# Three waves of expert tiles (13, 8, 18) instead of two (17, 22) in an attention and mixture-of-experts kernel

## What was changed

Two waves become three: 13 tiles out of the first five pairs, 8 more out of the first seven, 18 out of all. The first table is computed in the last full period of attention. The choice of pair `LAST - 1` (A and B) goes ahead of the last `spread(Z)`; the first tiles' transposes and up-projections go between the last sequence's scores and weighting. All tables lie in `p7`, the bank that already holds VectorE's small operands of the routing, and the output projection of Z gets `p7` too. It is computed ahead of the second table. Row and result transfers on GpSimd are gated by the count of finished up-projections (`behind_up`). Tiles 1 and 3 join the even ones below 14 whose relu is ScalarE's alone. The core of the diff:

```diff
-    EARLY = NP - 2
-    WAVE = EARLY * PT - (E - 1)
-    LENGTH = (WAVE, TILES - WAVE)
+    EARLY = (NP - 3, NP - 1)
+    START = [0] + [pairs * PT - (E - 1) for pairs in EARLY]
+    LENGTH = [end - start for start, end in zip(START, START[1:] + [TILES])]
@@ banks
-        projected = [... for bank in (av, p5)]
+        projected = [... for bank in (av, p5, p7)]
-            return projected[0 if b < NB - TAIL else 1]
+            return projected[0 if b < NB - TAIL else 1 if b < Z else 2]
-            bank, at = (av, NTK * DE) if k < EARLY - 1 else (p6, 0) if k < EARLY else (p7, NTK * DE)
+            bank, at = (av, NTK * DE) if k < LAST - 2 else (p6, 0) if k == LAST - 2 else (p5, NTK * DE) if k < LAST else (p7, NTK * DE)
@@ relu
-            return t % 2 == 0 and t < WAVE - 3
+            return t in (1, 3) or t % 2 == 0 and t < 14
@@ SyncE
+            FIRST, SECOND, THIRD = START
             e = experts(sp, 0)
-            row = loaded(sp, row_i[0][0:1, 0:WAVE], E * REGION)
-            for t in range(2):
+            for t in range(W1):
                 load_w1(t, e[t])
-            sp.wait_ge(rows_out[0], 16 * EARLY * PT)
-            for t in range(WAVE):
+            row = loaded(sp, row_i[0][0:1, 0:LENGTH[0]], E * REGION)
+            sp.wait_ge(rows_out[0], 16 * EARLY[0] * PT)
+            for t in range(SECOND):
                 load_rows(t, row[t])
-                if t in (1, 2, 4, 6):
-                    load_w1(t // 2 + 2, e[t // 2 + 2])
...
+            row = row + loaded(sp, row_i[1][0:1, 0:LENGTH[1]], E * REGION)
+            load_w1(SECOND - 1, e[SECOND - 1])
+            sp.wait_ge(rows_out[1], 16 * (EARLY[1] - EARLY[0]) * PT)
+            for t in range(SECOND, THIRD):
+                load_rows(t, row[t])
+            for t in range(SECOND, THIRD):
+                load_w1(t, e[t])
@@ ScalarE
-            place_v(Z)
-            for u in range(NU):
-                square(Z, u)
...
+            place_v(Z)
             e = experts(act, 0)
+            square(Z, 0)
             normalise(0)
             normalise(1)
+            square(Z, 1)
             copy_xwT(0)
             copy_xwT(1)
             normalise(2)
+            square(Z, 2)
+            exponent(LAST - 1)
@@ GpSimd
+            early_y(0, e[0])
+            pool.wait_ge(av_done, NB)
             scatter(NB - 5, [0])
...
+            behind_up(4)
+            scatter(B, [0])
+            send_result(0)
+            behind_up(5)
+            scatter(B, [1])
             norm2_root(LAST)
...
+            for t in range(3, 8):
+                send_result(t)
+            scatter(C, [0])
+            behind_up(11)
...
+            for t in range(8, TILES):
+                if t < 27:
+                    behind_up(14 + 5 * (t - 8) // 6)
                 send_result(t)
@@ VectorE, in the last full period
+                if p == PERIODS[-1]:
+                    first_counts(table)
+                    tiles_before(table)
                 if tail is not None:
                     residual(tail)
                     norm2_stats(tail)
                 if new is not None:
                     part_k(new)
+                if p == PERIODS[-1]:
+                    tiles_passed(table)
+                    tiles_packed(table)
+                    table_done(table, 0, tile_row)
@@ VectorE, behind gate_x(Z)
-            first_counts(first)
-            tiles_before(first)
-            tiles_passed(first)
-            tiles_packed(first)
-            table_done(first, 0, tile_row)
             residual(B)
             norm2_stats(B)
             spread(C)
             divide(C)
-            first_left(first)
+            e = experts(dve, 0)
+            route_logits(LAST - 1)
             residual(C)
             norm2_stats(C)
+            route_ahead(LAST - 1)
+            route_best(LAST - 1)
+            route_sum(LAST - 1)
+            route_score(LAST - 1)
+            route_onehot(LAST - 1)
             spread(Z)
+            route_place(LAST - 1)
+            route_taken(LAST - 1)
+            route_rows(LAST - 1)
             divide(Z)
@@ VectorE, pieces behind tile t
+                if t == 3:
                     residual(Z)
                     norm2_stats(Z)
+                if t == 4:
+                    later_counts(table, 1)
+                    tiles_before(table)
...
@@ TensorE
             project_o(B)
             weigh_second(C)
-            score(Z, 1)
-            score(Z, 2)
-            weigh_first(Z)
-            project_o(C)
-            weigh_second(Z)
...
+            score(Z, 1)
             e = experts(pe, 0)
-            pe.wait_ge(left_ready, 1)
             transpose_xw(0)
             transpose_xw(1)
-            for t in range(TILES):
+            weigh_unit0(Z)
+            score(Z, 2)
+            project_o(C)
+            pe.wait_ge(masked, NU * Z + 2)
+            weigh_piece(Z, 1, *both[0])
+            transpose_xw(2)
+            go_up(0)
+            go_up(1)
+            weigh_second(Z)
+            transpose_xw(3)
+            for t in range(2, TILES):
                 go_up(t)
-                if t == 1:
+                if t == 2:
+                    prefix(LAST - 1)
+                if t == 4:
                     project_o(Z)
-                if t == 4:
-                    prefix(LAST - 1)
+                if t == 10:
+                    prefix(LAST)
```

More of the change, by code:

```diff
@@ L174, in attention_moe_kernel @@
         passed = sb("passed", [1, WIDE, E])
-        row_i = [sb(f"row_i{w}", [1, WIDE], i32) for w in range(2)]
-        expert_i = [sb(f"expert_i{w}", [1, WORDS], i32) for w in range(2)]
+        row_i = [sb(f"row_i{w}", [1, WIDE], i32) for w in range(3)]
+        expert_i = [sb(f"expert_i{w}", [1, WORDS], i32) for w in range(3)]
         upto_w = sb("upto_w", [1, E + 1])
@@ L195, in attention_moe_kernel @@
         values_in = [bank[:, 0:NK * VW].rearrange("p (c d) -> p c d", c=NK) for bank in (av, p5)]
-        projected = [bank[:, 0:NTK * DE].rearrange("p (j d) -> p j d", j=NTK) for bank in (av, p5)]
+        projected = [bank[:, 0:NTK * DE].rearrange("p (j d) -> p j d", j=NTK) for bank in (av, p5, p7)]
         def output_bank(b):
-            return projected[0 if b < NB - TAIL else 1]
+            return projected[0 if b < NB - TAIL else 1 if b < Z else 2]
         den, rden = [p7[:, 448 + 32 * i:480 + 32 * i].rearrange("p (n r) -> p n r", r=2) for i in range(2)]
@@ L310, in attention_moe_kernel @@
         slots_ready = sem("slots_ready")
-        rows_out = [sem(f"rows_out{w}") for w in range(2)]
+        rows_out = [sem(f"rows_out{w}") for w in range(3)]
         table_step = sem("table_step")
         left_ready = sem("left_ready")
-        table_ready = [sem(f"table_ready{w}") for w in range(2)]
+        table_ready = [sem(f"table_ready{w}") for w in range(3)]
         xr_in = [sem(f"xr_in{i}") for i in range(XR)]
@@ L450, in load_rows @@
                 sp.dma_start(xr[t % XR][:, :], region[bass.ds(row, P), :]).then_inc(xr_in[t % XR], 16)
+            FIRST, SECOND, THIRD = START
             e = experts(sp, 0)
-            row = loaded(sp, row_i[0][0:1, 0:WAVE], E * REGION)
-            for t in range(2):
+            for t in range(W1):
                 load_w1(t, e[t])
-            sp.wait_ge(rows_out[0], 16 * EARLY * PT)
-            for t in range(WAVE):
+            row = loaded(sp, row_i[0][0:1, 0:LENGTH[0]], E * REGION)
+            sp.wait_ge(rows_out[0], 16 * EARLY[0] * PT)
+            for t in range(SECOND):
                 load_rows(t, row[t])
-                if t in (1, 2, 4, 6):
-                    load_w1(t // 2 + 2, e[t // 2 + 2])
-            for t in range(W1, WAVE):
+            for t in range(W1, SECOND - 1):
                 load_w1(t, e[t])
             e = e + experts(sp, 1)
+            row = row + loaded(sp, row_i[1][0:1, 0:LENGTH[1]], E * REGION)
[5 more added lines that the diff above has]
+                load_w1(t, e[t])
+            e = e + experts(sp, 2)
             LEAD, SOME = 4, 4
             def places(t):
-                t -= WAVE
-                return loaded(sp, row_i[1][0:1, t:min(t + SOME, TILES - WAVE)], E * REGION)
-            row = row + places(WAVE)
+                t -= THIRD
+                return loaded(sp, row_i[2][0:1, t:min(t + SOME, LENGTH[2])], E * REGION)
+            row = row + places(THIRD)
             for padded in pads_in:
                 sp.wait_ge(padded, 16)
-            sp.wait_ge(rows_out[1], 16 * (NP - EARLY) * PT)
-            for t in range(WAVE, TILES):
-                for n in range(WAVE if t == WAVE else t + LEAD - 1, min(t + LEAD, TILES)):
+            sp.wait_ge(rows_out[2], 16 * (NP - EARLY[1]) * PT)
+            for t in range(THIRD, TILES):
+                for n in range(THIRD if t == THIRD else t + LEAD - 1, min(t + LEAD, TILES)):
                     if n == len(row):
@@ L606, in normalised @@
             def normalised(t):
-                fresh = t < 2 or WAVE - 4 <= t < WAVE - 2
```

(134 more changed lines are left out.)

52 lines of the change are left out of this document (26 added, 26 removed).

## The computation

```python
x = x + attention(layernorm(x))       # A = (q k^T)^2, causal; o = A v / (sum A + 1e-5); o @ Wo
xn = layernorm(x).reshape(-1, 128)
scores = softmax(xn @ gate_w + gate_b)
topk_s, topk_i = top_k(scores, 2)
wf = dispatch(onehot(topk_i), topk_s)   # 4096 x 8, zero where not chosen
for i in range(8):
    h = relu(xn * wf[:, i:i+1] @ w1[i] + b1[i])      # 128 -> 512
    y = h @ w2[i] + b2[i]                            # 512 -> 128
    out = where(wf[:, i:i+1] > 0, y, out)
x = x + out
```

## The kernel as it stood

| what | before |
|---|---|
| median of 3 runs (lowest, highest) | 242.57 us (240.96, 243.46) |
| profiled execution: own time, span | 243.5 us, 241.7 us |
| mean granted TensorE clock | 0.993 |
| PE, PEld busy | 227.3 us (94%), 187.7 us (78%) |
| DVE, ACT, POOL busy | 171.1, 172.9, 179.5 us |

### One profiled run, no edit

How to read it: one execution, slowest core, us unless ns; L and a number is a source line. 1 busy time by engine, 2 the same in 40 slices (tenths; PEclk the granted TensorE clock), 3 DMA queues, 4 the chain that set the end, 5 groups by cost and what they waited for, 6 DMA issues and landing times.

```text
span 241.7 us, 9363 instructions
## 1 busy us (share of the span) xinstructions
PE 227.3 (94%) x3248; PEld 187.7 (78%) x3248; DVE 171.1 (71%) x709; ACT 172.9 (72%) x331; POOL 179.5 (74%) x188
## 2 busy tenths in 40 slices
PE   7898998999999999999999997879999999999992
PEld 2686776777777777777877765559899989999992
DVE  4894564887887887886785889679986546655661
ACT  2479877779879879879879766368768576766640
POOL 6677458658998998998997988925877777445554
PEclk9999999999999999999999999799999999999999
DMA  4799999999995100000000001475963598967310
GB/s 139 204 252 298 364 333 357 347 357 357 356 328 170 30 14 15 26 11 14 25 14 15 25 25 33 136 206 145 307 198 106 157 270 273 285 194 186 104 37 9
DMA packets 31710, 40.61 MB, mean 168 GB/s; under 512 B 3586, under 2 KB 24484, under 8 KB 31664
## 3 DMA queue, kind: packets, MB, share of 16 engines
q1 hardware_dynamic: 29392, 35.76, 49.4%
q0 software_dynamic: 2272, 4.25, 5.1%
HBM read 17.98 MB, written 22.48 MB: 167 GB/s over the span
## 4 chain that ended last, share of the span: by engine, by line
PE 70%; DVE 7%; ACT 7%; issue 4%; DMA 4%; SPq 3%; POOL 3%; ACTq 0%; DVEq 0%; POOLq 0%
PE sc L1272 30%; PE av L1272 22%; PE p L1272 15%; ACT scores L499 6%; PE p L1275 3%; DMA xr<-expert_rows 2%; DMA w_t<-in_L_ffn_w 2%; SPq L445 1%; POOL out L729 1%; POOL expert_rows L690 1%; SPq L450 1%; SPq L383 1%; DMA expert_rows<-rows,slot_i 1%; DVE y_sb L1212 1%; DVE hT L1195 1%
## 5 line engine op out<-in xcount | busy, mean ns | idle before, releaser
L499 ACT ACTIVATE scores<-sc 128x1792 f32<-128x1792 f32 (+1 forms) x48 | 76.5, 1595 | 25.8 <-PE sc L1272 25.2
L664 POOL TENSOR_TENSOR scores<-scores,causal 128x768 f32<-128x768 f32 (+1 forms) x48 | 78.6, 1648 | 18.7 <-ACT scores L499 18.3
L1272 PEld LDWEIGHTS sc<-q_sb,k_sb 32*128 32x128 f32 x1024 | 40.9, 185 | 21.2 <-ACT scores L499 14.0
L729 POOL DMA_INDIRECT out<-y_sb,xr x39 | 38.2, 980 | 23.1 <-DVE y_sb L1212 17.6
L1272 PE MATMUL sc<-q_sb,k_sb 32*128 32x64 f32 (+3 forms) x1024 | 51.0, 322 | 3.9 <-ACT scores L499 2.2
L1272 PE MATMUL sc<-xwT,w_t 128*128 128x128 f32 x312 | 41.5, 276 | 0.1
L616 ACT ACTIVATE hT<-sc,b_sb 128x128 f32<-128x128 f32 x92 | 28.2, 366 | 18.0 <-PE sc L1272 17.2
L1272 PE MATMUL av<-scores,v_ext 128*32 128x256 f32 (+3 forms) x1024 | 39.6, 306 | 1.2 <-POOL scores L664 0.8
L1272 PEld LDWEIGHTS sc<-xwT,w_t 128*128 128x128 f32 x312 | 37.9, 192 | 0.4 <-DMA w_t<-in_L_ffn_w 0.3
L690 POOL DMA_INDIRECT expert_rows<-rows,slot_i x32 | 32.5, 1017 | 7.0 <-issue 6.3
L1195 DVE TENSOR_SCALAR hT<-sc,b_sb 128x128 f32<-128x128 f32 x64 | 19.5, 347 | 22.0 <-PE sc L1272 20.5
(11 more groups left out here) (197 smaller groups left out, 335.3 us busy)
## 6 DMA issues: line engine op xcount, KB each, us to landing
expert_rows<-pad_rows SPq DMA_DIRECT2D x11, 1572.0 KB, 19.3
w_t<-in_L_ffn_w SPq DMA_DIRECT2D x39, 256.0 KB, 3.2
xr<-expert_rows SPq DMA_DIRECT2D x39, 65.5 KB, 3.4
rows<-in_L_attn_hidden_states SPq DMA_DIRECT2D x16, 128.0 KB, 2.9
out<-y_sb,xr POOLq DMA_INDIRECT x39, 3.4
b_sb<-in_L_ffn_b SPq DMA_DIRECT2D x1, 512.0 KB, 5.6
expert_rows<-rows,slot_i POOLq DMA_INDIRECT x32, 2.4
wk_sb<-in_L_attn_Wk SPq DMA_DIRECT2D x1, 128.0 KB, 2.7
```

What stands on the lines that cost most here:

```text
L499: nc.scalar.activation(unit(b, u)[:, :, :], sc[:, :, 0:WIDTH[u]], ACT.Square, scale=Q_SCALE).then_inc(squared, 1)
L664: nc.gpsimd.tensor_tensor(own, own, not_after(own), ALU.mult).then_inc(masked, 1)
L729: nc.gpsimd.indirect_dma_start(out=out.rearrange("b l d -> (b l) d"), out_offset=bass.IndirectOffsetOnAxis(ap=xr[t % XR][:, IDCOL:IDCOL + ...
L1272: return nc.tensor.matmul(o, lhsT=l, rhs=r, start=start, stop=stop)
```

## Forecast, written ahead of the run

Around 150 to 163 us a hand-over through VectorE's routing table and a row load, not TensorE's work, was taken as the bound. 242.57 - 4.7 + 0.6 + 0.7 = 239.2 us, range 236.6 to 242.6.

## Timing with the edit

Change in run time: +0.38%.

The changed kernel took 243.73 us (median of 42 executions, 241.41 to 245.44), the kernel before 242.75 us in the same comparison (42 executions). The ratio is 1.0038, 95% interval [1.0021, 1.0055]: slower by 0.4%, where 1.4% faster was forecast.

What follows compares the result with a forecast made beforehand.

Steps and rivals of the forecast that it cites:

- The front: Start of expert tiles: rows in time, first up-projection waits for the last square, about 154.5; tile 2's near 158.3, 4.7 us earlier.
- the table's steps ahead of the last keys: VectorE, last full period of attention: the first table's steps sit ahead of the keys; charged none to 0.5 us.
- What goes back: Losses against the front: 0.6 us for the last sequence's output projection, perhaps 0.7 us for ScalarE alone on five tiles' hidden rows.
- so what the front gains reaches the end: Behind the front: TensorE is full, 6.00 of 6, so the front's 4.7 us gain carries to the end.
- the later table work lies in slack: Behind the front: the third table and the gated scatters lie in slack, as do the tail's transfers.
- The other side: Table stalls scores 2 to 3 us; VectorE overloaded in tiles 4 to 13, TensorE waits: 245 us; slower by over 1% 0.14.

Runs made afterwards that it cites:

- the first four experiments: Changed kernel with: last pair's prefix at tile 12 (0.9932); 13 dummy matmuls in the wait (0.996); second wave's leftovers later (1.0007); prefix at 12, first wave's leftovers later (0.991).

## Looking back

### Why the prediction was wrong

**Main cause.** The gain at the start of the expert tiles came, and was lost again at tile 10. There TensorE stood for 3.46 us, waiting for VectorE's onehot of the last pair (the table of chosen experts that TensorE adds up), and then worked at half clock for about 3.4 us, which cost 1.6 us more. In the traces the changed kernel is 4.15 us ahead of the kernel before at tile 10 and 1.51 us behind it at tile 12. With TensorE's step on the onehot put one tile later and VectorE's table work spread around it, the 5.66 us lost over these two tiles became 1.05, and the kernel took 0.9898 times the kernel before [0.9862, 0.9933] instead of 1.0038 [1.0021, 1.0055].

**The front, right in kind, short in size.** The prediction said that rows would be there in time, that the first up-projection would then wait only for ScalarE's last square, and that tile 2's would start 4.7 us earlier. The rows were there, and the last square did release the first up-projection, as the chain of waits shows (start, us, what):

```profile
154.29 1.67 ACT scores L512
...
156.10 2.02 PE sc L1327 x16
```

But that square started at 154.29 us and not at 152.59 as in the kernel before, so the first up-projection came at 156.10 and not at about 154.5. Measured from a square near 140 us, tile 2 started 3.45 us earlier than in the kernel before, in each of six traces of kernels with this front, to 0.02 us. Of the 1.7 us by which the square was late, 1.39 us were a wait of TensorE for the onehot of pair `LAST - 2`. The squares ahead of that wait start within 0.1 us of those of the kernel before, so the table's steps ahead of the last keys, charged with 0 to 0.5 us, cost nothing to be seen. What made the onehot late was a piece that had no term: the leftovers of the first wave (1.7 us on VectorE, 140.69 to 142.42) directly ahead of the choice. Moved behind that routing they no longer delayed the onehot, but stood ahead of VectorE's read of TensorE's next output bank, and the wait ahead of the next weighting rose from 0.37 to 1.42 us; 0.41 us were won in each of three traces. No run had them behind both.

**What goes back, too high.** The last sequence's output projection cost 0.46 us, where 0.6 was charged. For ScalarE doing the first five tiles' hidden rows alone 0.7 was charged, and nothing was seen: tiles 5 to 10 start 1.90 us apart, and no wait of TensorE for a relu stands between 138 and 182 us. These two errors point the other way and offset most of the front's: 4.7 - 1.3 is 3.4 us net, and the changed kernel was 3.5 us ahead at tile 2 and 4.15 at tile 10. That the forecast looks right up to there is partly luck.

**The step that failed.** The prediction held that behind the front TensorE is full, 6.00 of 6, "so what the front gains reaches the end", and that the later table work lies in slack. That busy share was read from 204 to 210 us, where VectorE works only on relu and sums (3.4 us of 6). From 168 to 180 us VectorE (third pair of numbers) was busy 5.1 to 5.6 of 6 us in the kernel before already, and TensorE waited there 0.5 us for the same onehot:

```profile
168.00:174.00 6.00, 6.00 (x54) 6.00 (x55) 5.62 (x25) 4.87 (x17) 4.80 (x7) 1.00 0.88 260
174.00:180.00 6.00, 5.49 (x52) 5.25 (x52) 5.08 (x29) 3.93 (x14) 4.63 (x6) 1.00 0.74 241
```

The change gave this stretch more work for VectorE, a second table's leftovers of 1.2 us directly ahead of the choice, and put TensorE's step on the onehot straight after an up-projection, where the kernel before has a down-projection and a transpose between them. At tile 9 VectorE was a whole tile behind: TensorE had that tile's up-projection done at 174.5 us and VectorE began its relu at 176.39, with 2.5 us of leftovers and choice still between it and the onehot. Each edit shows a part. Moving TensorE's step alone from tile 10 to 12 gave 241.4 us (0.9932), since the wait came back as 0.8 us at TensorE's read of the second wave's table and 1.2 us for the relu of tile 11. Taking only the leftovers out of the way shortened the wait to 2.3 us and the two tiles by 1.2 us in the trace, but gave 1.0007 [0.9976, 1.0038], too close to call.

**The clock, left out.** No term of the sum stood for it. Filling the wait with 13 dummy matmuls left the wait where it was and gave 0.996 [0.9926, 0.9994] instead of 1.0038: 1.9 us, give or take 0.9, where the two traces differ by 1.6 us over the two tiles. The kernel before had such a stretch as well, at about 153.3 to 156.7 us behind its own waits, so the change traded one for the other. The Trainium skill, page "TensorE: Matmul & The Clock Gate", section "Part 1: The HAM clock gate", says that the throttled clock is the default and activity releases it. The trace agrees: after the idle stretch the granted clock was 0.50 from 181 to 183 us with TensorE at work, and 1.00 again from 184.

**The other side, named but underrated.** The prediction did name this way out: the second table and the routing pieces overload VectorE in tiles 4 to 13 and TensorE waits, 245 us. It gave 14% to slower by over 1% and 22% to within 1%, where the result fell. VectorE's 5.1 to 5.6 of 6 us in just those tiles of the kernel before was the row to weigh it by. The other half of that sentence, scores stalled by 2 to 3 us by the table ahead of the last keys, did not come; the stall of 1.39 us stood behind the keys and came from the leftovers.

**A gain not forecast.** In the kernel before, the five tiles from 15 to 20, where its two waves met, took 10.5 us, where the pace elsewhere makes 9.5; in the changed kernel they keep the pace, and 0.97 us came back between tile 12 and tile 38. The sum closes: -3.53 at tile 2, -0.62 to tile 10, +5.66 to tile 12, -0.97 to tile 38 is +0.54 us in the traces; the medians say +0.98.

### What to carry to other kernels

Where a busy engine must take one small result from another engine in the middle of its stream, compare where each of them stands at that point in its own order; the busy share of a stretch elsewhere says nothing about it. Such a meeting can be too early for one side and too late for the other: here tile 10 made TensorE wait 3.5 us, and with VectorE's table work spread out tile 12 made VectorE wait 1.0 us and tile 11 made TensorE wait 0.4 us. A small piece of work that is moved out of the way of one meeting can stand in the way of the next: the first wave's leftovers took their wait with them to VectorE's next read of a bank, and of 1.4 us only 0.4 were won. Price a wait of TensorE with the slow matmuls that may come behind it, and read the clock column before calling a busy window full. To compare traces whose starts differ, measure from an event that the change has not moved; that turned a spread of 1.9 us in the starts of tile 2 into one of 0.03.

### What the runs showed of the hardware

The time of the changed kernel goes with the mean granted clock of the execution, though the work is the same:

| mean granted clock of the span | executions | median us |
|---|---|---|
| 0.998 | 6 | 242.1 |
| 0.991 to 0.993 | 21 | 243.4 |
| 0.986 | 17 | 244.6 |

So the same kernel lost clock by different amounts from execution to execution, and the medians of the groups lie 2.5 us apart, against 4 us between the fastest and the slowest. Only one of these executions was traced (clock 0.992), with its 3.46 us wait; that the waits of the others were as long is not shown. The kernel before is spread likewise, with clocks of 0.984 to 1.000 in the 27 executions beside the first four experiments.

Shorter waits were followed by the low clock too: behind the 2.3 us wait of the kernel with the leftovers moved it fell to 0.72 in the next window, and around two waits of 0.8 and 1.2 us, with the prefix at tile 12, to 0.85. With the same edit and the front's leftovers moved it stayed at 1.00 behind waits of 0.8 and 1.3 us.

Reading a table into registers in the middle of an engine's stream showed as 0.86 us of VectorE's queue at the line that does it, in the kernel with the prefix at tile 11.

One small operation of VectorE, on 1x8 numbers, took 0.89 to 0.90 us in all six traces with the changed kernel's front, where it began beside a mask of GpSimd and ended within 0.05 us of the mask; in the three traces where it came behind the mask it took 0.21 to 0.23. Other 1x8 operations beside the same mask took 0.15. At 0.2 us the leftovers ahead of the onehot, and the wait for it, would be some 0.7 us shorter: an estimate from these times. That it waited for GpSimd is argued from these times; no run tests it.
